# State-space sublayer: the gate's projection in a block ahead of the loop, and a new order of the loop's work

### Which function is being tuned?

```python
def _L0_attn_ref(x, Win, Wout, A_log, dt_bias, conv_w_x, conv_w_b, conv_w_c):
    DIM, H, P, N = (256, 32, 64, 128)          # K = 4 taps
    proj = x @ Win.T                            # split into x_ssm, z, Bm, Cm, dt_raw
    ...
    dt = jax.nn.softplus(dt_raw + dt_bias)
    xc = jax.nn.silu(_causal_conv(x_ssm, conv_w_x))
    Bc = jax.nn.silu(_causal_conv(Bm, conv_w_b))
    Cc = jax.nn.silu(_causal_conv(Cm, conv_w_c))
    A = -jnp.exp(A_log)
    decay = jnp.exp(dt * A)
    dtx = dt[..., None] * xc
    def step(h, inp):
        dec_t, dtx_t, B_t, C_t = inp
        h = dec_t[..., None, None] * h + dtx_t[..., None] * B_t[:, :, None, :]
        return (h, jnp.einsum('bhpn,bhn->bhp', h, C_t))
    ...                                         # y: the scan's outputs
    y = y * jax.lax.rsqrt(jnp.mean(y * y, axis=-1, keepdims=True) + 1e-06)
    y = y * jax.nn.silu(z)                      # z is the gate
    return y.reshape(B, T, H * P) @ Wout.T
```

### What does the change do?

The gate's projection leaves the loop. In the first block TensorE now computes all of z: 32 groups (4 groups of channels by 8 sequences) of six matmuls of 512 columns, with the weights split in two parts and x likewise, in banks 4 to 7. The gate's weights come in four transfers from an array of their own, GpSimd splits them, and ScalarE writes silu(z) to `gated`. The high part of x is now made by ScalarE. In the loop, each product goes to the bank of its decay sums, the turned x to banks 6 and 7; mixes, products, outputs, decay exps and weighings are reordered, and the second half of the raw weights is awaited by another signal.

```diff
@@ ahead of the loop @@
+                    for g in range(4):
+                        landed = s.loaded if g == 0 else s.weights0
+                        sync.dma_start(z_raw[g].rearrange("p (c n) -> p c n", c=DC), p.dram["ssm_z"][g]).then_inc(landed.up(16), 16)
                     p.load_next(sync)
...
+                    def project_z(g, b):
...
+                        products = [(kw, kx, c) for kw, kx in ((0, 0), (0, 1), (1, 0)) for c in range(DC)]
+                        for kw, kx, c in products:
+                            ins = nc.tensor.matmul(z_bank(n)[:, :], (XT_hi, XT_lo)[kx][:, c, b * P:(b + 1) * P],
+                                                   z_split[g % 2][kw][:, :].rearrange("p (c n) -> p c n", c=DC)[:, c, :],
...
+                    for n in range(16):
+                        project_z(n // 8, n % 8)
                     pe.wait_ge(s.dt_ready.sem, s.dt_ready.at(0))
...
+                    for n in range(16, 32):
+                        project_z(n // 8, n % 8)
...
+                    for n in range(32):
+                        g, b = divmod(n, 8)
+                        act.wait_ge(s.z_psum.sem, s.z_psum.at(n))
+                        nc.scalar.activation(gated[:, 4 * g:4 * g + 4, b * P:(b + 1) * P], z_bank(n)[:, :].rearrange("p (k n) -> p k n", k=4), ACT.Silu
...
@@ the loop, TensorE @@
                         else:
-                            pe.wait_ge(s.square_ready.sem, s.square_ready.at(m + -2))
-                            pe.wait_ge(s.mixed_ready.sem, s.mixed_ready.at(m * 4 + -5))
                             pe.wait_ge(s.dtx_ready.sem, s.dtx_ready.at(m * 2 + -1))
                             for g in range(4):
+                                if g == 2:
+                                    pe.wait_ge(s.square_ready.sem, s.square_ready.at(m + -2))
                                 decay_sums(m + -1, g)
                         if has_a:
                             project(m, r, 1)
                         if has_b:
                             pe.wait_ge(s.conv_silu.sem, s.conv_silu.at(m * TILES + -1))
-                            pe.wait_ge(s.decays_ready.sem, s.decays_ready.at(m * 4 + -1))
                             products(0)
-                            pe.wait_ge(weights_here[1].sem, weights_here[1].at(m * 16 + -1))
-                            project_z()
-                            outputs(0)
                             products(1)
                         if has_a:
                             project(m, r, 2)
                         if has_b:
+                            products(2)
+                            products(3)
+                        if has_a:
+                            project(m, r, 3)
+                        if has_b:
+                            outputs(0)
                             outputs(1)
-                            pe.wait_ge(s.z_ready.sem, s.z_ready.at(m + -1))
-                            products(2)
                         if has_a:
                             pe.wait_ge(s.conv_silu.sem, s.conv_silu.at(m * TILES))
                             turn_x(0)
-                            project(m, r, 3)
-                        if has_b:
-                            outputs(2)
-                            products(3)
-                        if has_a:
-                            pe.wait_ge(s.dtx_ready.sem, s.dtx_ready.at(m * 2))
                             turn_x(1)
                             project(m, r, 4)
                         if has_b:
+                            outputs(2)
                             outputs(3)
                         if has_next:
                             project(m + 1, 1 - r, 0)
@@ the loop, ScalarE @@
-                            for g in range(4):
-                                decay(m + -1, g)
+                            decay(m + -1, 0)
+                            decay(m + -1, 1)
+                        if has_a:
+                            tap(m, r, 1)
+                        if has_b:
+                            decay(m + -1, 2)
+                            decay(m + -1, 3)
                         if has_a:
                             act.wait_ge(s.cb_psum.sem, s.cb_psum.at(m * 4 + -5))
                             silu(m, r, 0)
-                            tap(m, r, 1)
-                        if has_b:
-                            act.wait_ge(s.z_psum.sem, s.z_psum.at(m + -1))
-                            nc.scalar.activation(gated[:, bass.ds(m + -1, 1), :].rearrange("p o n -> p (o n)"), p.psum[:, 6 * 512:8 * 512], ACT.Silu
...
+                            tap(m, r, 2)
                             silu(m, r, 1)
-                            tap(m, r, 2)
                             tap(m, r, 3)
@@ the loop, VectorE @@
                         if has_b:
                             mix(0)
+                            mix(1)
                         if has_a:
                             convolve(m, r, 1)
                         if has_b:
-                            mix(1)
+                            mix(2)
+                            mix(3)
                         if has_a:
                             convolve(m, r, 2)
-                        if has_b:
-                            mix(2)
-                        if has_a:
                             weigh_x(0)
                             convolve(m, r, 3)
-                        if has_b:
-                            mix(3)
-                        if has_a:
                             weigh_x(1)
                             convolve(m, r, 4)
```

More of the change, by code:

```diff
@@ L216, in ssm_weights @@
     z = wz.reshape(n, P, D).transpose(0, 2, 1)
-    return np.concatenate([tiles, z], axis=2).reshape(n, DC, P, 2, 3 * P).transpose(0, 3, 2, 1, 4)
+    tiles = np.concatenate([tiles, np.zeros_like(z)], axis=2).reshape(n, DC, P, 2, 3 * P).transpose(0, 3, 2, 1, 4)
+    return tiles, wz.T.reshape(DC, P, 4, 4 * P).transpose(2, 1, 0, 3)
 def extra_arrays(i):
@@ L223, in extra_arrays @@
     experts = i["L2_ffn_expert_masks"]
-    return {"ctx_rows": np.ascontiguousarray(i["ctx_1024"].transpose(1, 0, 2)), "pick": np.ascontiguousarray(np.concatenate([pick(1), pick(2)], axis=1)), "ssm_in": np.ascontiguousarray(ssm_weights(i["L0_attn_Win"])), "expert_masks": np.ascontiguousarray(experts.transpose(0, 2, 1).reshape(len(experts), DC, P, D).transpose(0, 2, 1, 3)),
+    return {"ctx_rows": np.ascontiguousarray(i["ctx_1024"].transpose(1, 0, 2)), "pick": np.ascontiguousarray(np.concatenate([pick(1), pick(2)], axis=1)), "ssm_in": np.ascontiguousarray(ssm_weights(i["L0_attn_Win"])[0]),
+            "ssm_z": np.ascontiguousarray(ssm_weights(i["L0_attn_Win"])[1]), "expert_masks": np.ascontiguousarray(experts.transpose(0, 2, 1).reshape(len(experts), DC, P, D).transpose(0, 2, 1, 3)),
             "mask_columns": np.ascontiguousarray(mask.T), "mask_row": mask.reshape(1, B * P),
@@ L1683, in state_space @@
             dtx = spare(2, B, P)
-            bc = [[spare(T) if (r, k) == (1, 3) else sb2(f"bc{r}{k}", [P, T])[:, :] for k in range(TILES - 1)] for r in range(2)]
+            early = [sb2(f"bc0{k}", [P, T])[:, :] for k in range(2)]
+            late = spare(T)
             XT_hi = sb2("XT_hi", [P, DC, T], F32R)
@@ L1689, in state_space @@
             third = sb2("third", [P, 2, SSM_H], BF16)
-            dta3 = bc[0][0][:, :B * 3 * SSM_H].rearrange("p (b k h) -> p b k h", b=B, k=3)
-            rest = bc[0][1]
+            dta3 = early[0][:, :B * 3 * SSM_H].rearrange("p (b k h) -> p b k h", b=B, k=3)
+            rest = early[1]
             ones = p.c("ones").rearrange("p (o n) -> p o n", o=1).broadcast_to([P, DC, P])
@@ L1701, in state_space @@
             assert taken[0] <= ARENA[1]
-            with nc.Block(no_gpsimd_drain=True) as block:
+            with ExitStack() as first, nc.Block(no_gpsimd_drain=True) as block:
+                z_split = [[first.enter_context(nc.sbuf_tensor(f"ssm_z{r}{k}", [P, T], F32R)) for k in range(2)] for r in range(2)]
                 row = lambda t: t.rearrange("p (o n) -> p o n", o=1).broadcast_to([P, B, SSM_H])
+                z_raw = [gated[:, 12 + g, :] for g in range(4)]
+                z_bank = lambda n: bank[4 + n % 4]
@@ L1705, in _ @@
                 @block.sync
                 def _(sync):
+                    for g in range(4):
+                        landed = s.loaded if g == 0 else s.weights0
+                        sync.dma_start(z_raw[g].rearrange("p (c n) -> p c n", c=DC), p.dram["ssm_z"][g]).then_inc(landed.up(16), 16)
                     p.load_next(sync)
+                @block.gpsimd
+                def _(pool):
+                    ones8 = p.c("ones").rearrange("p (o n) -> p o n", o=1).broadcast_to([P, 8, P])
+                    for g in range(4):
+                        if g == 1:
+                            pool.wait_ge(s.weights0.sem, s.weights0.at(47))
+                        if g >= 2:
+                            pool.wait_ge(s.z_psum.sem, s.z_psum.at(8 * (g - 2) + 7))
```

(63 more changed lines are left out.)

### What did one profiled run look like?

One profiled execution on the slowest core, in us unless ns is written; L12 is line 12 of the kernel. 1 busy time (PEld: TensorE's weight loads), 2 busy tenths in 40 slices (PEclk: granted clock), 3 DMA queues, 4 the chain that ended last, 5 costly groups with the idle time before them and its releaser, 6 DMA issues. The chain is left out here.

```text
span 2156.5 us, 32415 instructions
## 1 busy us (share of the span) xinstructions
PE 1645.3 (76%) x11633; PEld 1226.8 (57%) x11662; DVE 1434.9 (67%) x2376; ACT 728.7 (34%) x1143; POOL 476.9 (22%) x549
## 2 busy tenths in 40 slices
PE   2799999998886888166747458889995988888353
PEld 2687888887773564022446234677764875556221
DVE  3588777877225754899576673554446993677977
ACT  0466556665221441233224111333331002345111
POOL 0233323332000421277112002210001322143000
PEclk9899999999897786588869667999996997999555
DMA  2000000000000000000100002000002210100000
GB/s 106 25 24 21 29 29 29 28 16 23 0 0 21 2 7 32 0 0 0 42 3 2 25 0 100 2 19 1 1 1 64 73 39 27 51 4 2 1 0 20
DMA packets 13206, 46.80 MB, mean 22 GB/s; under 512 B 1715, under 2 KB 2356, under 8 KB 11830
## 3 DMA queue, kind: packets, MB, share of 16 engines
q1 hardware_dynamic: 13110, 45.49, 6.1%
HBM read 44.43 MB, written 1.05 MB: 21 GB/s over the span
## 5 line engine op out<-in xcount | busy, mean ns | idle before, releaser
L2024 DVE SCALAR_TENSOR_TENSOR arena<-psum,arena 128x1016 f32<-128x1016 f32 (+2 forms) x240 | 303.9, 1267 | 100.2 <-ACT arena L1960 94.5
L859 DVE TENSOR_REDUCE limits<-psum 128x4 f32<-128x512 f32 (+2 forms) x256 | 148.3, 620 | 95.2 <-PE psum L719 59.0
L1855 PE MATMUL psum<-ssm_XT_hi,ssm_split 128*128 128x512 f32 x640 | 196.0, 409 | 17.3 <-POOL ssm_split L1813 10.9
L827 ACT ACTIVATE PT<-psum 128x1024 f32<-128x1024 f32 x112 | 108.6, 1021 | 120.5 <-PE psum L750 120.5
L719 PE MATMUL psum<-K,QR 32*128 32x256 f32 (+1 forms) x320 | 125.0, 475 | 26.6 <-POOL K L695 16.4
L1960 ACT ACTIVATE arena<-psum,arena 128x1024 f32<-128x1024 f32 x80 | 89.0, 1112 | 158.3 <-PE psum L1855 158.3
L1855 PEld LDWEIGHTS psum<-ssm_XT_hi,ssm_split 128*128 128x128 f32 x640 | 117.4, 193 | 39.5 <-POOL ssm_split L1813 14.0
L2370 PE MATMUL psum<-expert,x 128*128 128x256 f16 x1024 | 114.7, 277 | 16.8 <-POOL expert L2356 16.8
L1812 POOL TENSOR_TENSOR ssm_split<-arena,const 128x256 fp32r<-128x256 f32 x80 | 58.4, 730 | 291.0 <-DMA arena<-in_ssm_in 164.3
L2508 POOL TENSOR_TENSOR fed<-dtx,b_all 128x1024 f32<-128x1024 f32 x32 | 103.1, 3243 | 77.8 <-ACT b_all L2557 44.3
L2370 PEld LDWEIGHTS psum<-expert,x 128*128 128x128 f16 x1024 | 101.5, 99 | 29.8 <-issue 16.9
(11 more groups left out here) (415 smaller groups left out, 3691.9 us busy)
## 6 DMA issues: line engine op xcount, KB each, us to landing
arena<-in_ssm_in SPq DMA_DIRECT2D x32, 384.0 KB, 3.1
expert_mask<-in_expert_masks SPq DMA_DIRECT2D x32, 256.0 KB, 2.6
arena<-in_L_xattn SPq DMA_DIRECT2D x1, 5120.0 KB, 15.1
arena<-in_L_ffn SPq DMA_DIRECT2D x1, 2592.0 KB, 9.1
arena<-in_L_xattn SPq DMA_DIRECT2D x2, 1280.0 KB, 5.4
arena<-in_L_attn SPq DMA_DIRECT2D x1, 2272.0 KB
arena<-in_L_ffn SPq DMA_DIRECT2D x1, 2176.0 KB, 8.5
arena<-in_L_xattn SPq DMA_DIRECT2D x1, 1667.0 KB, 6.8
```

Of the source, the lines that this page charges most:

```text
L827: nc.scalar.activation(PT[:, u % 2, 2 * k:2 * k + 2, :, :].rearrange("p r h q -> p (r h q)"), p.psum[:, (2 + 2 * k) * 512:(4 + 2 * k) * 51 ...
L859: ins = nc.vector.tensor_reduce(limits[:, u % 2, r, :, k], score_bank(r)[:, :].rearrange("p (h k) -> p h k", h=4)[:, :, lo:hi], AX.X, ALU. ...
L1855: ins = nc.tensor.matmul(bank[tile_bank(r, tile) + half][:, :], w_part(tile, kw, c), x_part(kx, c, slice(half * 512, (half + 1) * 512)), s ...
L2024: ins = nc.vector.scalar_tensor_tensor(out[:, :, ago:], product[:, :, :P - ago], tap, out[:, :, ago:], ALU.mult, ALU.add)
```

### How fast was the old version?

| what | value |
|---|---|
| time, median of 3 runs | 2153.0 us (2151.56 to 2155.67) |
| the profiled execution's own time | 2158.32 us |
| span of its trace | 2156.5 us |
| mean granted TensorE clock | 0.854 of full speed |
| busy: TensorE, VectorE, ScalarE, GpSimd | 76%, 67%, 34%, 22% |
| one trip of the loop (two successive square sums on VectorE) | 298.82 to 328.65 us |

### What did the forecast say?

The prediction took TensorE's order of work to set the old loop's pace, with both engines about equally loaded afterwards. It summed 31 in front - 69 for fifteen trips - 4 = -42, about 2111 us, range 2094 to 2138.

### Faster or slower?

The edit saved 2.7% of the run time.

The changed kernel takes 2096.5 us (median of 4, 2094.9 to 2103.9), and the kernel before, run beside it, 2154.3 us: a ratio of 0.973, 95% interval 0.969 to 0.977. The two profiled spans differ by 61.7 us (the profiled execution of the kernel before was 4 us longer than its median).

| stretch | before, us | after, us | difference |
|---|---|---|---|
| start to the loop's first transfer | 50.8 | 83.2 | +32.5 |
| to the first square sum on VectorE (first pair, first full trip) | 69.1 | 58.3 | -10.8 |
| 13 full trips, sum to sum | 387.7 | 321.8 | -65.9 |
| the last full trip | 29.8 | 24.8 | -5.1 |
| the last, half-empty trip | 22.6 | 15.0 | -7.6 |

A forecast was written before the change was run, and what follows sets the result against it.

The forecast's parts named there:

- TensorE sets the pace; the gate's 3.65 us come off each trip.: Old loop: TensorE, busy 28.37 of 29.85 us, bounds the trip by its order; removing the gate's projection leaves about 24.6 us.
- VectorE's two waits of 2.05 us: Old loop: VectorE twice idles 2.05 us before a convolution, behind a ScalarE tap that itself waits for a projection.
- Two mixes at a time, so that each convolution finds its tap ready.: New loop: giving VectorE two mixes at a time has each convolution's tap ready, leaving about 24.5 us per trip on VectorE.
- The trip of 25.2 us.: New loop: walking the new order through finds only small waits, a trip of about 25.2 us, saving 15 x 4.6 = 69 us.
- The price in front, 31 us.: Front block: the gate's 44 us of matmuls start near 34.5 us and the block ends near 82, 31 us later.
- The prediction's way to end slower: Loop: equal engine loads expose waits; at 28 us a trip, 28 us return against 34 in front, about 2157 us; slower 0.07.
- The warm clock, 2 to 3 us.: Loop start: the clock, already warm from the front block's work, may gain 2 to 3 us.
- 31 - 69 - 4: Whole kernel: 31 us paid in front, 69 saved over fifteen full trips, another 3 to 4 in the half-empty last: -42 us.

### Why was the prediction right, and where it was not?

The prediction was 2111 us, 42 us less than before; 2096.5 us were measured, inside its range and near its fast end. The direction and the price in front were right. Three things were not: what held the old loop, what in the new order makes the taps ready, and the size of what came back.

**The main cause.** The loop's trip fell from 29.8 to 24.75 us, 71 us over the 14 full trips from the first square sum on, against 32.5 us paid in front. VectorE's work per trip did not change (23.66 and 23.55 us); its waits went. It took three parts together. Down to the fourth row each was measured on top of the one before; the last row puts the matmuls of the old gate's projection back into the loop of the fourth:

| loop (the gate is in front in all but the first) | trip, us |
|---|---|
| before (gate in the loop, old order) | 29.8 |
| gate in front, old order | 29.5 |
| and ScalarE's taps 1 and 2 ahead of the silus | 27.3 |
| and all of the new order (products, mixes, outputs, banks) | 24.75 |
| all of the new order, with TensorE's old load put back | 28.0 |

The 2.55 us of the fourth row were not taken apart further. The two swaps of tap and silu with the gate still in the loop were not run either; there the whole new order gave 1.8 us.

**"TensorE sets the pace; the gate's 3.65 us come off each trip."** This step failed as an account of the old loop. With the gate in front and the old order kept, the kernel took 2185.4 us: the trip fell by 0.3 us only, and the front's price made the kernel 1.5% slower than before. VectorE's two waits of 2.05 us were put down to taps that waited for projections. ScalarE's rows of the kernel before show what stood ahead of those taps:

```profile
303.98 1.28 ACT L1969 ACT_TABLE_LOAD   x1 [0.60 <-DVE arena L2024]
...
305.27 1.06 ACT L1969 ACTIVATE sin<-arena 128x1024 f32<-128x1024 f32 x1
306.23 1.10 ACT L1960 ACTIVATE arena<-psum,arena 128x1024 f32<-128x1024 f32 x1
...
311.27 1.06 ACT L1969 ACTIVATE ssm_bc<-arena 128x1024 f32<-128x1024 f32 x1 [1.96 <-DVE arena L2024]
...
312.74 1.11 ACT L1960 ACTIVATE arena<-psum,arena 128x1024 f32<-128x1024 f32 x1 [0.41 <-PE psum L1855]
```

At 305.27 and 311.27 a silu, which waits for the convolution just ended, runs first (the first of them behind a table load of 1.28 us), and the tap follows. The first tap's projection was over at 303.64, so it waited for nothing else; only the second then waits for its projection too, 0.41 us. So convolution, silu, tap, convolution was a ring through ScalarE that held the loop about as tightly as TensorE's load did, and taking away either alone showed little: 0.3 us with the load off and the old order, 1.8 us with the new order and the load put back, where TensorE was busy 27.95 of 28.02 us. The releaser that the row names, a tap, was right; what the first tap had waited for was the instruction in front of it in ScalarE's own list.

**"Two mixes at a time, so that each convolution finds its tap ready."** The taps are ready in the new loop, but two mixes alone do not make them so. With ScalarE's old list alone put back into the changed kernel, which keeps two mixes at a time, convolution 1 waited 1.59 us for its tap again and convolution 2 0.94, and the trip was 27.1 us. The prediction did not name ScalarE's new list, which the change held: that its trip came out near 25.2 us is in part luck.

**The trip of 25.2 us.** Walking the new lists through gave 25.2 us, and 24.75 were measured: a little too careful. The prediction put VectorE at 24.5 us, 23.66 and the steps between instructions. With a third of the projections' matmuls left out the trip was 23.6 us, all but 0.35 us of it VectorE's work, so the steps cost far less than that, and VectorE's list is the floor that the new order nearly reaches.

**The price in front, 31 us.** Measured: 32.5 us to the loop's first transfer. Starting near 34.5 and ending near 81 to 82 was right (33.1 and 82.3). With the gate left out altogether the sublayer ended 34 us earlier. The prediction's way to end slower used a price of 34 us against its own 31, and with 28 us back that gives 2159 us, not 2157.

**The warm clock, 2 to 3 us.** The mechanism did not happen: TensorE idled 5.7 us between the gate's last matmul and the loop's first, and the first projection ran at a granted clock of 0.52, the lower level, as before (0.50). The gate's first 5.5 us ran at 0.50 too, behind a pause of 2.2 us.

**Terms that were too small.** The prediction summed 31 - 69 - 4, where 69 stands for fifteen full trips and 4 for the half-empty one at the end. The two traces show +32.5 in front, -77.2 for the fifteen full trips (6.2 of it in the first), -7.6 for the half-empty trip, and -4.6 in the half trip of the first pair ahead of them (36.8 to 32.3 us), which never held the gate and which the prediction put at nothing. That half trip has no mixes; with the two swaps of tap and silu alone it fell from 36.7 to 33.1 us in the old loop, and with ScalarE's old list it rose to 34.1 in the new one, so much of its gain is that list's. The half-empty trip took 19.0 us in the new order with the old load put back: 3.6 us of its gain go with the new order, 4.0 with the gate, and the prediction's 3 to 4 had only the size of one of them. These terms add up to -56.9, near the 57.8 us between the two medians. The other -4.8 us lie in sublayers that the change does not touch; with the same code there, that stretch took 1506 to 1511 us in the other profiles and 1516 where the gate was left out, so nothing shows that they belong to the change.

### What carries over to other kernels?

When an engine waits, follow the releaser one step further: the first tap that VectorE waited for had its projection, but stood behind a silu in ScalarE's own list, and that silu waited for VectorE. An in-order list on an engine that is idle two fifths of the time can close such a ring; look for a consumer (the silu) placed ahead of a producer (the tap) for the busiest engine, and try swapping them, since it costs two lines: with the load off TensorE it gave 2.2 us a trip. Here taking work off the engine that looked full paid only once the ring was open: before, moving 3.65 us out of a trip gave back 0.3, and the new order with the load still there gave 1.8.

### What did the runs show of the hardware?

In the front block VectorE's short steps ran several times longer while GpSimd split the gate's weights. The timeline of the changed kernel:

```profile
30.70 2.34 POOL L1732 TENSOR_TENSOR ssm_z<-ssm_gated,ssm_z 128x1024 fp32r<-128x1024 f32 x1 [30.24 <-ACT ssm_z L1771]
...
30.97 0.42 DVE L1786 TENSOR_TENSOR arena<-psum,arena 128x256 f32<-128x256 f32 x1 [0.65 <-PE psum L1753]
31.43 1.89 DVE L1788 SCALAR_TENSOR_TENSOR arena<-arena 128x256 f32<-128x256 f32 x1
...
33.44 2.39 POOL L1731 TENSOR_TENSOR ssm_z<-ssm_gated,const 128x1024 fp32r<-128x1024 f32 x1 [0.40 <-DMA ssm_gated<-in_ssm_z]
...
33.80 2.17 DVE L2670 TENSOR_SCALAR arena<-arena 128x256 f32<-128x256 f32 x1 [0.48 <-ACT arena L1773]
```

The steps at 31.43 and 33.80 took 0.43 and 0.29 us before, when GpSimd was idle there. Here each ends within 0.3 us after the GpSimd instruction beside it (33.32 after 33.04, 35.97 after 35.83). The Trainium skill, SBUF — State Buffer, section Who interferes with whom, says that a VectorE instruction with two SBUF inputs (31.43) contends with a GpSimd instruction that reads SBUF, that `tensor_scalar` (33.80) can enter a mode with two ports that does so too, where whoever issues first holds the shared ports for the whole instruction, and that one with at most one SBUF input outside those modes does not contend. The trace agrees on all three: the step at 30.97, whose other input is in PSUM, took 0.42 us beside GpSimd, as before. The delay cost nothing here, because TensorE worked on the gate meanwhile: VectorE was done with the input of the decay sums at 44.2 us, and TensorE came to them at 57.86.
